# Attention 0 with longer lags between its steps, another order within a slot, and the context copied by ScalarE

**Trace summary.** The page is one execution under the profiler, slowest core; times in us unless marked ns, Lnnn a source line. Parts: engine busy times, 40 slices in busy tenths (PEclk is TensorE's granted clock), DMA queues, the critical chain, the costliest instruction groups (busy, mean ns, idle before and its releaser), DMA issues. The chain is left out here.

```text
span 1485.5 us, 25181 instructions
## 1 busy us (share of the span) xinstructions
PE 1369.3 (92%) x6899; PEld 1045.8 (70%) x6899; DVE 1004.5 (68%) x2483; ACT 660.3 (44%) x1778; POOL 467.2 (31%) x1097
## 2 busy tenths in 40 slices
PE   4899999799999999998997999999999999999999
PEld 4688887688888888887875555565556555656577
DVE  5566564688888888886346676767676867676511
ACT  2333333355555555555003454545545453645520
POOL 2233130554455445443111223222222323231130
PEclk7899999999999999999999999999999999999999
DMA  6643420100100100000100002010101010101000
GB/s 189 160 135 89 134 58 16 33 17 16 32 16 16 32 16 27 20 0 1 45 4 17 8 8 60 16 32 16 31 15 31 15 31 8 38 8 44 23 22 22
DMA packets 48758, 55.83 MB, mean 38 GB/s; under 512 B 17720, under 2 KB 43408, under 8 KB 48688
## 3 DMA queue, kind: packets, MB, share of 16 engines
q1 hardware_dynamic: 48688, 55.04, 13.1%
HBM read 53.45 MB, written 1.31 MB: 37 GB/s over the span
## 5 line engine op out<-in xcount | busy, mean ns | idle before, releaser
L1688 ACT ACTIVATE PT<-PS 128x512 f32<-128x512 f32 (+3 forms) x384 | 185.2, 490 | 251.3 <-PE PS L1214 248.2
L1247 PE MATMUL PS<-PT,V 128*65 128x512 f32 (+3 forms) x768 | 290.0, 486 | 7.2 <-DVE BIG L1516 3.7
L1212 PE MATMUL PS<-QH,KHL 128*128 128x512 f32 (+3 forms) x384 | 199.0, 519 | 0.0
L1819 POOL TENSOR_SCALAR_AFFINE_SELECT PT<-PT 128x128 f32<-128x128 f32 x256 | 88.3, 352 | 350.1 <-ACT PT L1688 349.4
L1466 DVE CUSTOM_DVE_ANT_0 PS<-PS,MASKW 128x128 f32<-128x128 f32 (+3 forms) x256 | 126.1, 496 | 92.5 <-PE PS L1228 73.6
L1247 PEld LDWEIGHTS PS<-PT,V 128*65 128x65 f32 x768 | 98.4, 137 | 94.2 <-issue 45.7
L1228 PE MATMUL PS<-KHL,QH 128*128 128x512 f32 (+3 forms) x384 | 137.9, 360 | 8.4 <-DVE MN L1466 5.3
L924 ACT ACTIVATE PB<-PS,MX 128x256 f32<-128x256 f32 x128 | 60.8, 475 | 183.7 <-DVE MX L847 183.7
L1214 PE MATMUL PS<-QL,KH 65*128 65x512 f32 (+3 forms) x384 | 133.3, 348 | 0.0
L1807 POOL TENSOR_TENSOR TMP<-RAW,T 128x160 f32<-128x160 f32 x128 | 67.4, 548 | 161.4 <-DVE RAW L1482 97.2
L1470 DVE TENSOR_REDUCE MN<-PS 128x1 f32<-128x512 f32 x128 | 87.5, 683 | 30.8 <-PE PS L1228 30.8
(11 more groups left out here) (243 smaller groups left out, 3334.7 us busy)
## 6 DMA issues: line engine op xcount, KB each, us to landing
WR<-in_w SPq DMA_DIRECT2D x24, 384.0 KB, 3.3
ROWS<-reciprocals SPq DMA_DIRECT2D x32, 256.0 KB, 3.5
BIG<-routing_weights SPq DMA_DIRECT2D x16, 384.0 KB, 5.3
BR<-in_b SPq DMA_DIRECT2D x24, 192.0 KB, 3.3
BIG<-routing_weights SPq DMA_DIRECT2D x16, 256.0 KB, 4.8
BIG<-in_gate_t SPq DMA_DIRECT2D x8, 384.0 KB, 5.8
BIG<-in_up_t SPq DMA_DIRECT2D x8, 384.0 KB, 6.4
BIG<-in_down_t SPq DMA_DIRECT2D x8, 384.0 KB, 6.8
```

Source lines behind the costliest of these rows:

```text
L1212: nc.tensor.matmul(bank, KHL[:, p, j * P:(j + 1) * P], QH[:, hh, first:first + w], start=True, stop=False)
L1247: ins = nc.tensor.matmul(PS[0:HD1 + 1, B_O, first - half * 512:512], V1[:, p, j, :], PT[:, at:at + w], start=(j == 0), stop=end)
L1688: nc.scalar.activation(PT[:, at:at + w], PS[:, B_ST + c % 3, 0:w], ACT.Exp).then_inc(expd, 1)
L1819: g_.affine_select(out=x, in_=x, pattern=[[1, P]], compare_op=ALU.is_ge, fill=zero, base=0, channel_multiplier=-1).then_inc(kept, 1)
```

**Starting point.**

| what | value |
|---|---|
| time, median of 3 runs | 1491.9 us |
| the profiled execution: time, span of its records | 1487.22 us, 1485.5 us |
| TensorE busy in the span | 1369.3 us (92%) |
| VectorE busy in the span | 1004.5 us (68%) |
| ScalarE busy in the span | 660.3 us (44%) |
| GpSimd busy in the span | 467.2 us (31%) |
| 360 to 420 us: ScalarE, GpSimd busy | 33.36 us, 28.98 us |
| 674.09 to 704.61 us, from the last projection to the last product with the values | 30.52 us |

**Reference program.**

```python
q = apply_rope(rmsnorm(q, qn_w), pos)
...
cs = jnp.einsum('bhsd,bcd->bhsc', q, ck) * scale
cs = jnp.where(cmask, cs, -1000000000.0)
sink_s = jnp.einsum('bhsd,hd->bhs', q, sink_k) * scale
attn = jax.nn.softmax(jnp.concatenate([cs, sink_s[..., None]], axis=-1), axis=-1)
ctx_c = jnp.einsum('bhsc,bcd->bhsd', attn[..., :C], cv) + attn[..., C:] * sink_v[None, :, None, :]
lk = apply_rope(rmsnorm(lk, kn_w), pos)
ls = jnp.einsum('bhsd,bhtd->bhst', q, lk) * scale
lmask = (d >= 0) & (d <= WIN)
lattn = jax.nn.softmax(jnp.where(lmask, ls, -1000000000.0), axis=-1)
ctx_l = jnp.einsum('bhst,bhtd->bhsd', lattn, lv)
merged = 0.5 * (ctx_c + ctx_l)
out = merged.transpose(0, 2, 1, 3).reshape(B, S, NH * HD) @ Wo + bo
```

**Patch.** The lags of the turn, the scores, the turn of the probabilities and the values go from 1, 2, 4 and 5 slots to 3, 4, 6 and 7; the normalisation gets a lag of its own, 5 (it was 3, one behind the scores). Within a slot TensorE now has the order scores, turn, projection, values, turn of the probabilities. VectorE takes maxima and normalisation ahead of rotation and bias, and the rotation stands one slot later. ScalarE takes the copy of the turned probabilities ahead of the exponentials, moves the squares and the upper half of the weights to other slots, and takes over the copy of the context (512 columns, twice a head) from VectorE.

```diff
--- before.py
+++ after.py
@@ -694,7 +694,7 @@
         Q0 = QKT[:, 0, :]
         K0 = QKT[:, 1, :]
 
-        LAG_TURN, LAG_SCORES, LAG_TURN_P, LAG_VALUES = 1, 2, 4, 5
+        LAG_TURN, LAG_SCORES, LAG_NORMALISE, LAG_TURN_P, LAG_VALUES = 3, 4, 5, 6, 7
         B_PJ, B_QK, B_S, B_PT, B_CTX = 0, 2, 3, 5, 6
 
         def lagged(i, t, lag):
@@ -777,20 +777,20 @@
 
                 def step(i, p):
                     for t in range(T):
-                        if real(i, H0):
-                            project(i, p, t)
+                        h, u = lagged(i, t, LAG_SCORES)
+                        if real(h, H0):
+                            scores(h, 1 - p if t >= LAG_SCORES else p, u)
                         h, u = lagged(i, t, LAG_TURN)
                         if real(h, H0):
                             turn(h, u)
-                        h, u = lagged(i, t, LAG_SCORES)
+                        if real(i, H0):
+                            project(i, p, t)
+                        h, u = lagged(i, t, LAG_VALUES)
                         if real(h, H0):
-                            scores(h, 1 - p if t >= LAG_SCORES else p, u)
+                            values(h, 1 - p if t >= LAG_VALUES else p, u)
                         h, u = lagged(i, t, LAG_TURN_P)
                         if real(h, H0):
                             turn_p(h, u)
-                        h, u = lagged(i, t, LAG_VALUES)
-                        if real(h, H0):
-                            values(h, 1 - p if t >= LAG_VALUES else p, u)
                 step(0, 0)
                 step(1, 1)
                 with pe.Fori(2, H0 - 1, 2) as i:
@@ -856,31 +856,24 @@
                     v.tensor_scalar(PB[:, s, 2 * P:WIDTH0], PB[:, s, 2 * P:WIDTH0], RS[:, s, 1:2], 0.5,
                                     ALU.mult, ALU.mult).then_inc(p_ready, 1)
 
-                def copy_ctx(h, f):
-                    dve.wait_ge(ctx_done, T * h + 4 * f + 4)
-                    v.tensor_copy(CTXT[:, h, f * 512:(f + 1) * 512], PS[:, B_CTX + f, :]).then_inc(ctx_copied, 1)
-
                 def step(i, p):
                     for t in range(T):
-                        h, u = lagged(i, t, LAG_SCORES + 1)
-                        if real(h, H0):
-                            normalise(h, u)
-                        if real(i, H0):
-                            bias(i, p, t)
-                        if t == 0 and real(i - 1, H0):
-                            rope(i - 1, 1 - p, 0)
-                        if t == 4 and real(i - 1, H0):
-                            rope(i - 1, 1 - p, 1)
                         h, u = lagged(i, t, LAG_SCORES)
                         if real(h, H0):
                             maxima(h, u)
-                        h, u = lagged(i, t, LAG_VALUES + 1)
-                        if u % 4 == 3 and real(h, H0):
-                            copy_ctx(h, u // 4)
+                        h, u = lagged(i, t, LAG_NORMALISE)
+                        if real(h, H0):
+                            normalise(h, u)
+                        if t == 1 and real(i - 1, H0):
+                            rope(i - 1, 1 - p, 0)
+                        if t == 5 and real(i - 1, H0):
+                            rope(i - 1, 1 - p, 1)
+                        if t == 6 and real(i + 1, H0):
+                            lower_weights(i + 1, 1 - p)
+                        if real(i, H0):
+                            bias(i, p, t)
                         if t == 4 and real(i, H0):
                             square_sums(i, p, 0)
-                        if t == 6 and real(i + 1, H0):
-                            lower_weights(i + 1, 1 - p)
                         if t == 0 and real(i - 1, H0):
                             square_sums(i - 1, 1 - p, 1)
                 lower_weights(0, 0)
@@ -935,23 +928,31 @@
                     nc.scalar.activation(PT0[0:C0 + 1, s, 2 * P:3 * P], PS[0:C0 + 1, B_PT, 2 * P:3 * P],
                                          ACT.Copy).then_inc(pt_ready, 1)
 
+                def copy_ctx(h, f):
+                    act.wait_ge(ctx_done, T * h + 4 * f + 4)
+                    nc.scalar.activation(CTXT[:, bass.ds(h, 1), f * 512:(f + 1) * 512],
+                                         PS[:, B_CTX + f, :].unsqueeze(1), ACT.Copy).then_inc(ctx_copied, 1)
+
                 def step(i, p):
                     for t in range(T):
                         h, u = lagged(i, t, LAG_TURN)
                         if real(h, H0):
                             copy_qk(h, u)
+                        if t == 4 and real(i, H0):
+                            square(i, p, 0)
+                        if t == 0 and real(i - 1, H0):
+                            square(i - 1, 1 - p, 1)
+                        if t == 3 and real(i + 1, H0):
+                            upper_weights(i + 1, 1 - p)
+                        h, u = lagged(i, t, LAG_TURN_P)
+                        if real(h, H0):
+                            copy_pt(h, u)
+                        h, u = lagged(i, t, LAG_VALUES)
+                        if u % 4 == 3 and real(h, H0):
+                            copy_ctx(h, u // 4)
                         h, u = lagged(i, t, LAG_SCORES)
                         if real(h, H0):
                             exps(h, u)
-                        h, u = lagged(i, t, LAG_TURN_P)
-                        if real(h, H0):
-                            copy_pt(h, u)
-                        if t == 3 and real(i, H0):
-                            square(i, p, 0)
-                        if t == 4 and real(i + 1, H0):
-                            upper_weights(i + 1, 1 - p)
-                        if t == 7 and real(i, H0):
-                            square(i, p, 1)
                 upper_weights(0, 0)
                 step(0, 0)
                 step(1, 1)
```

**Estimate beforehand.** The prediction took TensorE, with holes, to bound attention 0: slots of 3.11 instead of 3.40 us gain 35 us, less about 2 us for the longer pipeline, so 33 us net and 1459 us, range 1449 to 1474 us.

**Outcome.** The changed kernel takes 1429.6 us (median of 4 runs, 1427.04 to 1432.23), the kernel before beside it 1492.18 us.

What follows compares the result with a forecast made beforehand.

Steps and rivals of the forecast that it cites:

- TensorE bounds attention 0, with holes: In attention 0, TensorE sets the pace at 3.40 us a slot, 0.37 us of it mostly two waits.
- The forecast slot: Attention 0's slots, 3.03 us unimpeded, were to take about 3.11 us, a gain of 0.29 each, 35 in all.
- VectorE's load: In attention 0, losing two context copies (1.36 us a head) takes VectorE from 23.1 to 21.7 us a head.
- The lags: Rotation two slots ahead of its turn instead of one removes TensorE's 6.6 us wait; normalised probabilities ready a slot ahead.
- The ends of the pipeline: Two slots more cost at most 3 us each at the pipeline's end, part returns at its start: about 2 us.
- The other side: Exponentials queue behind turn and copies, VectorE stalls and paces: 0.1 us more a slot, near 1508 us; chance of slower 0.05.

**Why the prediction was wrong.**

**The main cause.** VectorE and ScalarE paced attention 0 in a closed loop: maxima on VectorE, exponentials on ScalarE, normalisation on VectorE, with the bias and the rotation between the normalisation and the next maxima, and almost nothing between the maxima and the wait. In two heads VectorE was busy for 46.4 us and waited 7.1 us for the exponentials, together 53.5 of 54.5 us, while ScalarE waited 23.6 us for the maxima. The change puts the maxima ahead of the normalisation of the tile before, so that rotation and bias run beside the exponentials. With this one order undone in the changed kernel the time rose from 1429.6 to 1486.0 us, 56.4 of the 62.6 us and almost back to the kernel before (a ratio of 0.9974). That order is needed but not enough: with the longer lags and early maxima alone, all else as before, the kernel took 1477.9 us, and with ScalarE's order added 1463.4 us. The rest came with TensorE's order and the smaller moves, which no run took apart.

**"TensorE bounds attention 0, with holes": the step that failed.** I read TensorE's 92% busy and its two waits (22.0 us for the copied probabilities and 6.6 us for the rotation, in 340 us) as the limit and its faults. They were where the slow slot showed. With ScalarE's copy put ahead of its exponentials and nothing else changed, the first wait vanished, the one for the rotation grew to 32.2 us in 260 us, and the time stayed at 1490.7 us, a ratio of 0.9999 (0.9987 to 1.0012). Right in the main was the end state: after the change TensorE runs without a hole, though VectorE, busy for 58.51 of 60 us, stands close behind it.

**The forecast slot.** I took 3.03 us for an unimpeded slot of TensorE, one eighth of a head, and left 0.08 us of holes in it, 3.11 us against 3.40 before, a gain of 0.29 us a slot or 2.3 us a head. A head measured 23.49 us, 2.94 us a slot: the gain is 0.47 us a slot, 3.77 us a head. Half of the miss in the slot is the holes: none stayed. The other half is its length: the one that I took is a full one, while the first tile of a head has no earlier tile and so fewer products in three of the eight slots (the slot with its scores measured 2.80 us, from 602.90 to 605.70 us). The Trainium skill's page "Perfetto Trace Analysis", section "Identifying the Most-Contended Engine", says that the busy share of matmuls is not a good measure of how close TensorE is to its limit, and that its arithmetic against the peak and the busy share of weight loads are to be taken instead. The trace agrees for the weight loads: they were busy for 46.19 of 54.5 us before, so a head with no gap between them would take 0.848 of its time (an estimate from this row). It came to 0.862, from 27.26 to 23.49 us, with 53.40 us busy (the second busy time):

```profile
360.00:414.50 54.50, 54.50 (x402) 53.40 (x401) 53.31 (x140) 37.20 (x145) 38.90 (x92) 1.00 0.09 25
```

The matmuls' 49.93 of 54.5 us before would have allowed only 8%.

**VectorE's load.** I counted the two context copies that leave VectorE, 1.36 us a head, as room that it needs. In the kernel before they cost nothing: they stood in the wait for the exponentials, and moved alone to ScalarE they changed the time by a ratio of 0.999 (0.9981 to 1.0). In the kernel after, where VectorE has hardly a wait left, they cost 10.2 us when put back. Nor did VectorE's work fall to the 21.7 us a head that I forecast: it went from 23.2 to 22.8 us (46.40 us in two heads before, 281.54 us in the 290 us from 310 to 600 us after). What the copies took away came back in the normalisation of the 65 columns, eight times a head and 0.18 us longer each, for a reason that the last section shows.

**The lags.** I credited the longer lags with the end of TensorE's wait for the rotation, and the mechanism was right. Its size was not: two slots shorter, and with the rotation a slot earlier again but all else as changed, the kernel took 1457.2 us, 27.6 us more than with them. I also said that the probabilities would now be normalised a slot ahead of their turn; they already were, since all five distances grew by the same two slots.

**The ends of the pipeline.** I charged 2 us for two slots more. The last head with the emptying of the pipeline took 6.6 us less instead (51.2 to 44.6 us), since the slots without a projection also wait less.

**The other side.** I feared that the exponentials, now behind ScalarE's two copies of the same slot, would make VectorE wait longer. With the maxima first there is a whole slot for them: VectorE's wait for them went from 43.8 us in 340 us to 1.7 us in 290 us. The fear named the right loop and the wrong sign; that VectorE already waited 43.8 us for ScalarE in 340 us, while ScalarE waited 147.3 us for VectorE's maxima there, was the sign that this loop paced the kernel.

**What to carry to other kernels.**

Before pricing the waits of the busiest engine, add busy time and waits for each of the others: an engine whose work and waits for one partner fill the stretch, while that partner waits for it, is a candidate for the pacer, here at 85% busy. In this kernel the loop was opened by order, not by load: with the next maxima ahead of the normalisation, work that needs neither came to stand between the request to ScalarE and the use of its answer. Moving work off an engine that waits in a loop gained nothing here, since the work stood in the wait, and the order that opens the first loop, with the longer lags but nothing else, brought only a ratio of 0.9926, against 0.958 for the whole change, while a second loop ran through TensorE.

**What the runs showed of the hardware that I had not expected.**

Single instructions of VectorE and GpSimd changed their length without any change to them. The normalisation of the 65 columns (L856) went from 318 to 497 ns on average and a step of the inverse square root on GpSimd (128x8) from 201 to 549 ns, while VectorE's split of the weights fell from 1540 to 952 ns. Two of these groups before, in 310 to 650 us (line, operation and count, busy us and mean ns, idle us before it):

```profile
L817 DVE TENSOR_TENSOR WRL<-WR,WRH 128x768 fp32r<-128x768 f32 x13 | 20.0, 1540 | 0.0
...
L81 POOL TENSOR_TENSOR NRM<-NRM,NC 128x8 f32<-128x8 f32 x75 | 15.0, 201 | 5.9
```

and after, in 310 to 600 us:

```profile
L81 POOL TENSOR_TENSOR NRM<-NRM,NC 128x8 f32<-128x8 f32 x73 | 40.1, 549 | 5.7
...
L817 DVE TENSOR_TENSOR WRL<-WR,WRH 128x768 fp32r<-128x768 f32 x12 | 11.4, 952 | 0.0
```

The length went with what ran on the other engine at the time. In 310 to 600 us of both traces every normalisation of the 65 columns took 0.25 us with GpSimd idle or at a 128x8 step, 0.44 to 0.52 us when it met GpSimd's 128x128 multiplication, and 1.03 us when it met its 128x512 multiplication. The split of the weights took 1.54 us beside the 128x512 multiplication before. After the change it takes 0.95 us beside a 128x8 step, and there it is this step, 0.20 to 0.36 us elsewhere, that lasts as long as the split:

```profile
519.99 0.95 DVE L817 TENSOR_TENSOR WRL<-WR,WRH 128x768 fp32r<-128x768 f32 x1
520.05 0.95 POOL L80 TENSOR_TENSOR NRM<-NRM 128x8 f32<-128x8 f32 x1
```

VectorE's sum of work so stayed near what it was, though two copies a head had left it. The Trainium skill's page "SBUF — State Buffer", section "Who interferes with whom", says that VectorE and GpSimd share a pair of ports, and that for some instructions whichever engine issues first holds the pair to the end of its instruction while the other stands still. The lengths fit that; the traces show which pairs go with which lengths, but no run shows that the ports are the reason.
